# Last query product of each attention head with high and low weights side by side

### What is the reference?

```python
q_hk  = (hidden_q @ Wq.T).reshape(B, S, H, K)
q_big = jnp.einsum('bshk,hkq->bshq', q_hk, w_kc_q)          # 384 wide
q_big = _apply_rope(q_big, sin_q, cos_q)
q_r   = jnp.einsum('bshq,hqr->bhsr', q_big, W_qr)           # 64 wide
k_r   = jnp.einsum('bld,hdr->bhlr', kv_r, W_kr)
attn  = softmax(jnp.einsum('bhsr,bhlr->bhsl', q_r, k_r))
ctx_c = jnp.einsum('bhsl,bld->bhsd', attn, kv_r)
```

### Which lines change?

The host stores W_qr once. On the chip a tile `wc` holds, for each slice, the 64 high columns beside the 64 low columns, as one weight of 128 columns. `chain_c` is now two matmuls per slice (high and low input) where it was three: the upper half of the bank then holds the product with high weights, the lower half the product with low weights, and the query is the sum of the halves. ACT rounds the upper half to the high queries and copies these to the other half (two instructions for one, each on 64 partitions); DVE takes the rest of the upper half and adds the lower half to it (two for one). The low queries are stored on that half alone which meets the high keys; the other half is set to zero once, at the start. The splits of the weights on ACT and POOL are two instructions each for one. The orders in a head are changed on PE, ACT, DVE and POOL. The diff is cut: further moves of single calls in the lists of PE, ACT and DVE, in the first two score tiles and a few later, and the first head of a batch, are left out.

```diff
-WK = D + 2 * CQ
+WK = D + CQ + QT * R
...
-    wr = pair("wr", [P, 2 * CQ])
-    wr_in = sb("wr_in", [P, 2 * CQ])
+    wr = pair("wr", [P, CQ])
+
+    wc = sb("wc", [P, QT, 2, R], F32R)
+    wr_in = sb("wr_in", [P, CQ + QT * R])
+    wc_in = wr_in[:, CQ:].rearrange("p (m r) -> p m r", r=R)
...
+            nc.gpsimd.memset(f32(qc[0][1][R:P]), 0.0).then_inc(ident_ready, 1)
+            pool.wait_ge(ident_ready, 1)
+            nc.gpsimd.memset(f32(qc[1][1][0:R]), 0.0).then_inc(ident_ready, 1)
+            pool.wait_ge(ident_ready, 2)
...
-                pool.wait_ge(wr_hi, n + 1)
-                low(wr[1][:], wr_in[:], wr[0][:]).then_inc(wr_lo, 1)
+                pool.wait_ge(wr_hi, n * 2 + 1)
+                low(wr[1][:], wr_in[:, 0:CQ], wr[0][:]).then_inc(wr_lo, 1)
+                pool.wait_ge(wr_hi, n * 2 + 2)
+                low(wc[:, :, 1, :], wc_in, wc[:, :, 0, :]).then_inc(wr_lo, 1)
...
-                if at.has(2):
-                    keys_low(n + 2, at.p)
                 if at.has(-1):
                     pool.wait_ge(wo_hi, n)
                     low(wo[1][:], wo_in[:], wo[0][:]).then_inc(wo_lo, 1)
                 if at.has(1):
                     rope(n + 1, 0)
                     rope(n + 1, 1)
+                if at.has(2):
+                    keys_low(n + 2, at.p)
+                if at.has(1):
                     rope_low(n + 1, 0)
+                    rope(n + 1, 2)
                     rope_low(n + 1, 1)
-                    rope(n + 1, 2)
                     rope_low(n + 1, 2)
...
             def chain_c(n):
 
+
                 pe.wait_ge(rope_mult, n * 3 + 3)
+                pe.wait_ge(wr_lo, n * 2 + 2)
                 for m in range(QT):
                     if m != 1:
                         pe.wait_ge(rope_lo, n * 3 + max(2, m + 1))
-                    w = [t[:, CQ + m * P:CQ + (m + 1) * P] for t in wr]
-                    mm = split_product(item_bank[:], w, [t[:, m, :] for t in qr], m == 0, m == QT - 1)
+                    w = wc[:, m].rearrange("p a r -> p (a r)")
+                    nc.tensor.matmul(item_bank[:], w, qr[0][:, m, :], start=m == 0, stop=False)
+                    mm = nc.tensor.matmul(item_bank[:], w, qr[1][:, m, :], start=False, stop=m == QT - 1)
                 mm.then_inc(qc_ready, 1)
 
             def scores(at, t, c):
                 lo, width, _ = CHUNKS[c]
                 if t == 0 and c == 0:
-                    pe.wait_ge(qc_lo, at.n + 1)
+                    pe.wait_ge(qc_hi, at.n * 2 + 2)
+                    pe.wait_ge(qc_lo, at.n * 2 + 2)
...
                 score(1, 0)
-                score(1, 1)
                 turned(0, 0)
                 if at.fold and here and before:
                     pe.wait_ge(copied_o, n)
                 turned(0, 1)
+                score(1, 1)
+                if before:
+                    context(n - 1, 1, 0, at.h == 1)
                 score(1, 2)
                 score(1, 3)
-                if before:
-                    context(n - 1, 1, 0, at.h == 1)
                 turned(0, 2)
                 turned(0, 3)
                 if after:
...
+
+                score(3, 0)
+                score(3, 1)
+                score(3, 2)
+                if later:
+                    keys_between(at, 1)
+                score(3, 3)
+                turned(2, 0)
+                turned(2, 1)
                 if here:
                     context(n, 0, 0, at.h == 0)
-
-                score(3, 0)
-                if later:
-                    keys_between(at, 1)
-                score(3, 1)
-                turned(2, 0)
-                turned(2, 1)
-                score(3, 2)
-                if here:
-                    context(n, 0, 1)
                 turned(2, 2)
-                turned(2, 3)
-                score(3, 3)
                 if after:
                     if later:
                         keys_taken(at, 1)
                     chain_c(n + 1)
+                turned(2, 3)
+                if here:
+                    context(n, 0, 1)
                 if before:
                     project(at, 2)
                     project(at, 3)
...
-                hi(wr[0][:], wr_in[:]).then_inc(wr_hi, 1)
+                hi(wr[0][:], wr_in[:, 0:CQ]).then_inc(wr_hi, 1)
+                hi(wc[:, :, 0, :], wc_in).then_inc(wr_hi, 1)
+
+
+            def queries_hi(n, p):
+                act.wait_ge(qc_ready, n + 1)
+                hi(qc[p][0][0:R], item_bank[0:R]).then_inc(qc_hi, 1)
+                act.wait_ge(qc_hi, n * 2 + 1)
+                hi(qc[p][0][R:P], f32(qc[p][0][0:R])).then_inc(qc_hi, 1)
 
             def context_hi(n, half):
                 act.wait_ge(pv_done, n * 2 + (half + 1))
...
                 if after:
                     chain_hi(n + 1, 0)
+                exps(2)
+
+                if after:
                     chain_hi(n + 1, 1)
-                exps(2)
-
+                if before:
+                    context_hi(n - 1, 1)
+                if later:
+                    keys_hi(at, 1)
                 if after:
                     chain_hi(n + 1, 2)
                 turned(2, 0)
                 turned(2, 1)
-                if later:
-                    keys_hi(at, 1)
                 turned(2, 2)
                 turned(2, 3)
                 if after:
-                    act.wait_ge(qc_ready, n + 2)
-                    hi(qc[1 - at.p][0][:], item_bank[:]).then_inc(qc_hi, 1)
+                    queries_hi(n + 1, 1 - at.p)
                 exps(3)
...
+            def queries_lo(n, p):
+                own = slice(p * R, (p + 1) * R)
+                dve.wait_ge(qc_hi, n * 2 + 1)
+                low(q_rest[R:P], item_bank[0:R], qc[p][0][0:R]).then_inc(qc_lo, 1)
+                dve.wait_ge(qc_lo, n * 2 + 1)
+                nc.vector.tensor_tensor(qc[p][1][own], item_bank[R:P], q_rest[R:P], ALU.add).then_inc(qc_lo, 1)
...
+                    context_lo(n - 1, 1)
+
                 if later:
                     keys_lo(at, 1)
+                turned(2, 0)
+                maximum(3, 0)
+                turned(2, 1)
                 maximum(3, 1)
+                turned(2, 2)
                 maximum(3, 2)
                 maximum(3, 3)
-                turned(2, 2)
                 turned(2, 3)
                 shift(3)
                 if after:
-                    dve.wait_ge(qc_hi, n + 2)
-                    low(qc[1 - at.p][1][:], item_bank[:], qc[1 - at.p][0][:]).then_inc(qc_lo, 1)
+                    queries_lo(n + 1, 1 - at.p)
                 if before:
...
-    twice = lambda w: np.concatenate([w, w], axis=-1)
-    qr = twice(a["L0_xattn_W_qr"][:, order, :]).reshape(H, QT, P, 2 * R).transpose(0, 2, 1, 3).reshape(H, P, CQ)
+    qr = a["L0_xattn_W_qr"][:, order, :].reshape(H, QT, P, R).transpose(0, 2, 1, 3).reshape(H, P, QT * R)
```

More of the change, by code:

```diff
@@ L153, in attention @@
     fold_in = sb("fold_in", [P, C + D])
+    qc_lo0 = sb("qc0_lo", [P, S], F32R)
     with ExitStack() as shared:
         xn = [over(shared, f"xn{p}", [P, D]) for p in (0, 1)]
-    qc0 = pair("qc0", [P, S])
+    qc0 = sb("qc0_hi", [P, S], F32R), qc_lo0
     new_keys = pair("new_keys", [P, CH])
+    q_rest = sb("q_rest", [P, S])
     kvl = pair("kvl", [P, LT, C])
@@ L244, in load_rotary @@
                 if before is not None:
-                    sp.wait_ge(wr_lo, before)
+                    sp.wait_ge(wr_lo, 2 * before)
                 sp.dma_start(wr_in[:], one(w_first, h)[:, D:WK]).then_inc(wr_loaded, 16)
@@ L323, in _ @@
             batches(sp, load_weights)
-            sp.wait_ge(qc_lo, B * H)
+            sp.wait_ge(qc_lo, B * H * 2)
             for place, src, arrived in expert_inputs:
@@ L436, in chain_b @@
                 if m == 0:
-                    pe.wait_ge(wr_lo, n + 1)
+                    pe.wait_ge(wr_lo, n * 2 + 1)
                     pe.wait_ge(qa_lo, n + 1)
@@ L554, in head @@
                 score(0, 1)
+                score(0, 2)
                 turned_before(0)
                 turned_before(1)
-                score(0, 2)
                 if before:
@@ L593, in head @@
                 turned(1, 1)
+                score(2, 3)
                 turned(1, 2)
-                score(2, 3)
                 if before:
@@ L667, in batch @@
                 heads_of(pe, b, head, first, last)
-            pe.wait_ge(ident_ready, 1)
+            pe.wait_ge(ident_ready, 3)
             batches(pe, batch)
@@ L754, in head @@
                 turned_before(1)
+                if after:
+                    rotary_weights_hi(n + 1)
                 if before:
@@ L764, in head @@
                     hi(qk[0][:], item_bank[:]).then_inc(qa_hi, 1)
[L766 to L769, removed]
                 if before:
@@ L777, in head @@
                     hi(wo[0][:], wo_in[:]).then_inc(wo_hi, 1)
-                turned(0, 2)
+                turned(0, 0)
+                turned(0, 1)
                 if later:
                     key_weights_hi(n + 2, at.p)
```

(38 more changed lines are left out.)

### Where does the old version spend its time?

One profiled execution on the slowest core, in us unless ns is written; L12 is line 12 of the kernel. 1 busy time (PEld: TensorE's weight loads), 2 busy tenths in 40 slices (PEclk: granted clock), 3 DMA queues, 4 the chain that ended last, 5 costly groups with the idle time before them and its releaser, 6 DMA issues. The chain is left out here.

```text
span 2594.3 us, 45555 instructions
## 1 busy us (share of the span) xinstructions
PE 2381.6 (92%) x14696; PEld 2133.8 (82%) x14696; DVE 1998.8 (77%) x3989; ACT 1626.0 (63%) x4177; POOL 905.4 (35%) x737
## 2 busy tenths in 40 slices
PE   5999999987999999977999999979999999967976
PEld 3889899975899999966999999858999999865854
DVE  5888888877888888867888888867888888755445
ACT  3766666664777777646777777647677777552333
POOL 1333333312433333302333333313333333232443
PEclk8999999998999999988999999979999999957988
DMA  3222222212222222122222222212222221263766
GB/s 121 67 61 63 63 66 67 59 61 82 57 57 57 57 57 57 39 76 66 57 57 57 57 57 57 79 45 57 58 57 59 58 58 50 111 228 121 240 202 211
DMA packets 116095, 208.28 MB, mean 80 GB/s; under 512 B 15828, under 2 KB 59224, under 8 KB 113816
## 3 DMA queue, kind: packets, MB, share of 16 engines
q1 hardware_dynamic: 109608, 182.53, 23.7%
q0 software_dynamic: 5680, 18.62, 2.5%
q10 hardware_dynamic: 576, 4.19, 0.4%
HBM read 128.15 MB, written 31.20 MB: 61 GB/s over the span
## 5 line engine op out<-in xcount | busy, mean ns | idle before, releaser
L675 ACT ACTIVATE eT_hi<-turn_bank 128x512 fp32r<-128x512 f32 (+1 forms) x1024 | 485.6, 514 | 308.2 <-PE turn_bank L485 304.8
L866 DVE TENSOR_TENSOR eT_lo<-turn_bank,eT_hi 128x512 fp32r<-128x512 f32 (+1 forms) x1024 | 570.2, 583 | 121.7 <-ACT eT_hi L675 119.0
L985 DVE TENSOR_REDUCE mx<-score_bank 128x1 f32<-128x402 f32 (+1 forms) x1024 | 554.4, 567 | 102.1 <-PE score_bank L470 101.3
L747 ACT ACTIVATE e<-score_bank,nmax 128x402 f32<-128x402 f32 (+1 forms) x1024 | 592.0, 595 | 11.6 <-DVE nmax L990 11.6
L485 PE MATMUL turn_bank<-ident,e 128*128 128x128 f32 (+1 forms) x3328 | 465.9, 274 | 14.6 <-DVE eT_lo L866 13.5
L469 PE MATMUL score_bank<-kr,qc_hi 128*128 128x402 f32 (+1 forms) x1024 | 403.1, 394 | 31.9 <-ACT e L747 9.4
L485 PEld LDWEIGHTS turn_bank<-ident,e 128*128 128x128 f32 (+1 forms) x3328 | 389.5, 140 | 46.5 <-issue 11.3
L337 POOL TENSOR_TENSOR wr_lo<-wr_in,wr_hi 128x768 fp32r<-128x768 f32 x64 | 118.1, 1845 | 842.3 <-ACT wr_hi L675 842.3
L470 PE MATMUL score_bank<-kr,qc_lo 128*128 128x402 f32 (+1 forms) x1024 | 356.7, 348 | 0.0
L357 POOL TENSOR_TENSOR straight<-straight,turned_q 128x512 f32<-128x512 f32 x180 | 230.4, 1294 | 216.4 <-DVE turned_q L876 216.4
L337 POOL TENSOR_TENSOR qr_lo<-straight,qr_hi 128x512 fp32r<-128x512 f32 x188 | 241.2, 1298 | 67.4 <-ACT qr_hi L675 65.9
(11 more groups left out here) (213 smaller groups left out, 4199.6 us busy)
## 6 DMA issues: line engine op xcount, KB each, us to landing
wr_in<-in_w_first SPq DMA_DIRECT2D x64, 384.0 KB, 3.4
kr<-new_keys_hi SPq DMA_DIRECT2D x168, 100.5 KB, 2.2
kr<-new_keys_lo SPq DMA_DIRECT2D x168, 100.5 KB, 2.2
wq_in<-in_w_first SPq DMA_DIRECT2D x64, 256.0 KB, 2.6
wo_in<-wo_scratch SPq DMA_DIRECT2D x48, 256.0 KB, 2.7
h_scratch<-h SPq DMA_DIRECT2D x39, 256.0 KB, 2.8
early_ew<-in_expert_w SPq DMA_DIRECT2D x8, 1024.0 KB, 12.4
kr<-new_keys_hi SPq DMA_DIRECT2D x56, 99.0 KB, 2.2
```

The lines of the kernel that those rows point to most:

```text
L675: return nc.scalar.activation(out, in_, ACT.Copy)
L747: nc.scalar.activation(e32[:, lo:lo + width], score_bank[:, c, 0:width], ACT.Exp, bias=nmax[:, at.p, t:t + 1], accum_out=sums[:, at.p, t, ...
L866: return nc.vector.tensor_tensor(out, full, f32(high), ALU.subtract)
L985: nc.vector.tensor_reduce(mx[:, c:c + 1], score_bank[:, c, 0:CHUNKS[c][2]], AX.X, ALU.max).then_inc(max_part, 1)
```

### How long did it take before?

| | |
|---|---|
| time, median of 3 runs | 2591.81 us (2590.31 to 2595.57) |
| the profiled execution's own time, and its span | 2596.24 us, 2594.3 us |
| PE busy | 2381.6 us (92%), 14696 matmuls |
| DVE busy | 1998.8 us (77%) |
| ACT busy | 1626.0 us (63%) |
| POOL busy | 905.4 us (35%) |
| mean granted TensorE clock | 0.952 of full speed |

### What happened to the run time?

Faster: a run takes 1.8% less time than it did.

| | before | after |
|---|---|---|
| time, median (3 runs of before at first, 4 in the comparison) | 2591.4 us | 2543.04 us (2542.31 to 2544.11) |
| ratio after to before, 95% interval | | 0.9815 [0.9802, 0.9828] |
| span of the profiled execution | 2594.3 us | 2542.4 us |

The account below looks back on a forecast made before the run. TensorE was taken to bound the heads. From 2591.8 us the forecast took 44.6 us for the matmuls, added 3 us for batch starts, and took a few us for shrinking waits: about 2547 us, range 2532 to 2570.

Parts of the forecast that it names:

- The three matmuls: In each head's last query product, three fewer matmuls at 0.232 us each save 0.70 us, 44.6 us over 64 heads.
- the four batch starts: Nothing covers the added work there: about 1.3 us less 0.7 us each, some 3 us back.
- The longer chain: Between query product and next head's first score, extra ScalarE and VectorE instructions add about 1.3 us, covered by TensorE work.
- Waits that shrink: The 0.45 us wait for exponentials ahead of the next head's first score shrinks, a few us less in all.
- the moved turn and context part: Two TensorE calls placed behind the last query product, together about 1.7 us, cover the added 1.3 us.
- The strongest way to the other side: Moved calls make in-order lists wait, 1.3 us a head, outweighing the 0.70 saved: about 2630 us; chance of slower 0.07.

### Why was the prediction right in the sum, and which steps missed?

The forecast was 2547 us (2532 to 2570), faster with a chance of 0.88; the measured time is 2543.04 us. The main cause of the gain: TensorE bounds the heads and issues three matmuls of 512 columns fewer in each of the 64, and the new order of all four engines keeps the longer chain behind the product from stalling it. With three matmuls of each head put back into the changed kernel, nine again, it took 2583.29 us, so the matmuls are 40.3 of the 48.4 us. With the new product alone, in the old order, the kernel took 2604.79 us, slower than the 2591 of before: without the order the new product brings nothing.

- **The three matmuls.** The prediction took 0.232 us each from the spacing of their starts, not the 0.39 us that the profile gives as the duration of one, and 44.6 us in all. Measured: 40.3 us, 0.21 us for each of the 192 (some 37 to 45 us by the two intervals). The step was right, and a little too large. The traces show where some of it went: with six matmuls 14 of 56 heads start their first score 0.2 us late, at the distance from the low queries at which a waiting score starts, and in 28 heads the matmul after that score comes 0.28 us behind it in place of 0.19, together an estimate of 5 us; with nine matmuls in the changed kernel 2 of 56 heads do so. At the four batch starts, from the first matmul of the query product to the first score, three matmuls fewer gave 0.06 us each in the mean (9.22 us to 9.16), not 0.70. The Trainium skill, "TensorE: Matmul & The Clock Gate", section "Back-to-back issue gap", gives an isolated matmul of 512 columns at the higher clock a gap of N/2.4 + 2.5 ns, about 216 ns. The 232 ns in this trace are 7% above that, at a granted clock of 0.98. The same section's sustained 131 ns is not what these fp32 products take, and the measurement decides.
- **The longer chain is covered, at a cost only at the batch starts.** The prediction had about 1.3 us more of ScalarE and VectorE work in a chain, covered by a turn and a context part that now stand behind the product, and some 3 us lost at the four batch starts. With these two calls put back ahead of the product the kernel took 2643.28 us, so the cover is needed. The net loss at the batch starts was about right: from the first matmul of the query product to the first score it is 9.16 us after the change and 8.69 before, in the mean of the four, 2 us in all. But the sum takes the saved 0.70 us off twice there, in the 64 heads and in this net loss, which makes the forecast some 3 us too low. And the price of the chain was mis-sized as a whole: with nine matmuls in both and the new order in both, the new product took 2583.29 us and the old one 2572.96 us, so the chain and the divided weight splits still cost about 10 us (by the two intervals, between some 5 and 16). Some 2 of these lie at the batch starts (9.22 us against 8.78) and 4 in the mean period of the heads (32.21 us against 32.14, 60 heads); where the rest lies stays open.
- **Waits that shrink.** Here the step failed by size: "a few us" was the term, and the new order with the old product measured 2572.96 us, 18 us less than before. The prediction had read one head. The wait ahead of a head's first score was no single event of 0.45 us in one head. The step from the last output matmul to that score was 0.50 us in the median before and 0.23 us, the bare step of a matmul, with the new order; the mean over 56 heads was 33.2 / 56 = 0.59 us, so 0.36 us x 56 = 20 us went, about the 18 that were measured.
- **The misses offset each other.** By the runs the terms are 2591.0 - 18.1 (order) + 10.3 (chain) - 40.3 (matmuls) = 2543 us, where the prediction had less some 3, plus 3, less 44.6. The sum of the runs closes by itself, as each term is the difference of two kernels. That 2547 came so near to 2543 is partly luck: 15 us too little for the order stand against 7 too little for the chain and 4 too much for the matmuls.
- **That the moved turn and context part are what the order does** was too simple. In the old order with the new product, one move that puts a context part behind the product made the end of the head clean and still took 2602.34 us: the first score of the last tile then waited for exponentials (it came 0.64 us after the output matmul in the median, where 0.23 is the bare step), and the key product for DVE's rotary. The gain came only with the rest of the new order, on TensorE and on the other engines. Which of these moved calls are needed was not tried one by one.

The strongest way to the other side, new waits of 1.3 us a head and about 2630 us, did not come with the change. A loss of that size came when the turn and the context part were put back ahead of the product: 1.7 us more a head (33.36 - 31.65 in the mean period) and 2643 us.

### What carries over to other kernels?

On an engine that bounds the kernel, price a removed matmul by the spacing of starts (0.232 us here), not by its listed duration (0.39 us), and then ask how much of the time is lost again by the instructions that the other engines take on in its place. If those stand between the bound engine's last product and its next use, the gain is only as large as the independent work that can be put in between: here the same product of six matmuls made the kernel 0.4% slower in the old order and, with the new one, 1.85% faster. A call moved to cover one wait uncovers the place that it left, so look at both ends of the move, and at the in-order lists of the engines that feed each. Measure the cover by the steps between starts over all heads, too: a delay of 0.2 us in every second head of a long stretch was marked as no wait in the profile.

### What did the runs show of the hardware that was not expected?

Half the partitions saved no time. The high queries took 0.58 us on ACT with 64 partitions and 0.60 us with 128 before, and DVE's instructions 0.68 and 0.69 us with 64 partitions against 0.69 us with 128 (all 512 wide). So two half-height instructions in place of one doubled that part of the chain. The Trainium skill, "VectorE: DVE Perf Modes", section "The TRN2 errata — SBUF-src ops pay a fixed extra latency per instruction", has (N + 151) / 0.96 ns for an fp32 add of two tensors, 691 ns at N = 512. The trace agrees, with a median of 694 ns for the addition on 64 partitions.

A matmul that had waited was followed more slowly. In the kernel with the new product alone, 71 scores with a recorded wait were followed by the next matmul after 0.28 us in the median, and 953 without one after 0.19 us. So each of the small waits cost about 0.1 us more than the late start itself.
